# Expert steps from two tables, with the last batches' routing placed among them

**Trace summary.** The page is one execution under the profiler, slowest core; times in us unless marked ns, Lnnn a source line. Parts: engine busy times, 40 slices in busy tenths (PEclk is TensorE's granted clock), DMA queues, the critical chain, the costliest instruction groups (busy, mean ns, idle before and its releaser), DMA issues. The chain is left out here.

```text
span 1730.9 us, 35421 instructions
## 1 busy us (share of the span) xinstructions
PE 1306.8 (75%) x11164; PEld 845.1 (49%) x11165; DVE 1042.8 (60%) x3056; ACT 801.7 (46%) x1366; POOL 863.5 (50%) x1275
## 2 busy tenths in 40 slices
PE   4773399928988888835997278788899976957486
PEld 3663399912333333325997123333455545724364
DVE  3675155439888878514553577766766525759765
ACT  1552033212666666721332057676555547634374
POOL 3267355515435555643554567666644305456252
PEclk9985699955999999957999579998999998988798
DMA  6111122255223333014222200000000000000001
GB/s 182 39 38 49 48 68 67 63 156 108 69 69 79 80 83 81 22 61 114 67 67 83 71 1 1 1 1 1 2 2 2 2 1 1 2 0 1 1 1 49
DMA packets 86933, 79.32 MB, mean 46 GB/s; under 512 B 12031, under 2 KB 76799, under 8 KB 86496
## 3 DMA queue, kind: packets, MB, share of 16 engines
q1 hardware_dynamic: 76114, 56.63, 12.6%
q0 software_dynamic: 8704, 17.97, 3.1%
q10 hardware_dynamic: 1980, 3.00, 0.8%
HBM read 46.07 MB, written 31.48 MB: 45 GB/s over the span
## 5 line engine op out<-in xcount | busy, mean ns | idle before, releaser
L1342 ACT ACTIVATE grp_pt<-ps 128x1024 f32<-128x1024 f32 (+2 forms) x320 | 244.6, 799 | 218.2 <-PE ps L1419 139.9
L2316 DVE TENSOR_REDUCE soft_mx<-ps 128x2 f32<-128x1024 f32 (+3 forms) x256 | 201.3, 818 | 51.2 <-PE ps L2119 50.3
L973 POOL DMA_INDIRECT products<-moe_product,moe_rows_in x144 | 154.8, 1075 | 153.0 <-DVE moe_product L1054 147.4
L1997 ACT ACTIVATE arena<-ps 128x768 f32<-128x768 f32 (+1 forms) x192 | 167.0, 881 | 90.4 <-PE ps L2152 87.9
L993 ACT ACTIVATE moe_hid<-ps 128x512 f32<-128x512 f32 x144 | 86.0, 597 | 251.8 <-PE ps L1016 250.3
L1895 POOL TENSOR_SCALAR_AFFINE_SELECT arena<-arena 128x256 f32<-128x256 f32 (+1 forms) x192 | 92.5, 484 | 142.2 <-ACT arena L1997 141.4
L1439 PE MATMUL ps<-grp_pt,grp_vpad 128*32 128x160 f32 (+4 forms) x2048 | 146.7, 395 | 17.3 <-POOL grp_pt L1284 17.1
L1016 PE MATMUL ps<-moe_rT,moe_W_now 128*128 128x128 f32 x1152 | 157.2, 280 | 0.9 <-issue 0.9
L826 POOL DMA_INDIRECT sorted_rows<-route_row,route_target x128 | 126.8, 991 | 46.1 <-issue 30.0
L1016 PEld LDWEIGHTS ps<-moe_rT,moe_W_now 128*128 128x128 f32 x1152 | 143.6, 196 | 3.9 <-issue 3.8
L1284 POOL TENSOR_SCALAR_AFFINE_SELECT grp_pt<-grp_pt 128x256 f32<-128x256 f32 (+1 forms) x192 | 106.6, 564 | 75.8 <-ACT grp_pt L1342 74.8
(11 more groups left out here) (360 smaller groups left out, 2851.7 us busy)
## 6 DMA issues: line engine op xcount, KB each, us to landing
moe_rows_in<-sorted_rows SPq DMA_DIRECT2D x144, 65.0 KB, 1.8
arena<-products SPq DMA_DIRECT2D x32, 256.0 KB, 4.4
soft_kst<-soft_scratch_k SPq DMA_DIRECT2D x32, 192.0 KB
soft_scratch_q<-soft_parts SPq DMA_DIRECT2D x16, 192.0 KB, 2.8
soft_qst<-soft_scratch_q SPq DMA_DIRECT2D x32, 96.0 KB
soft_scratch_k<-soft_parts SPq DMA_DIRECT2D x14, 192.0 KB, 2.9
products<-moe_product,moe_rows_in POOLq DMA_INDIRECT x144, 2.4
x<-in_x SPq DMA_DIRECT2D x4, 512.0 KB, 7.1
```

The source lines that it names most:

```text
L973: pool.indirect_dma_start(k.products, bass.IndirectOffsetOnAxis(rows_in[:, u, DEST_COL:DEST_COL + 1].bitcast(U32), 0), product[:, u, :], N ...
L1342: act.activation(at.pair(pt[:, s % 2, :], pair, seg)[:, :, 0:w], ring[(chunks_before(m) + c) % 2][:, :, 0:w], ACT.Exp, scale=scale).then_i ...
L1997: act.activation(LATENT.pair(pt[:, s % 2, :], pair, seg)[:, :, 0:w], ring[second_turn(n, c) % RING3][:, :, 0:w], ACT.Exp, scale=scale).the ...
L2316: ins = dve.tensor_reduce(mx[:, tile, half, :, r], ring[first_turn(n, d) % RING3][:, :, at:at + keys], AX.X, ALU.max)
```

**Old kernel.**

| | us |
|---|---|
| median of 3 executions | 1735.41 |
| lowest to highest | 1733.73 to 1738.12 |
| profiled execution, own time | 1732.62 |
| profiled execution, span | 1730.9 |
| TensorE busy | 1306.8 (75%) |
| VectorE busy | 1042.8 (60%) |
| ScalarE busy | 801.7 (46%) |
| GpSimd busy | 863.5 (50%) |
| mean granted clock of TensorE | 0.878 |

**Computes.**

```python
x = x + linear_attention(layernorm(x))
x = x + ffn(layernorm(x), Wr, W1, W2)      # experts, first layer
x = x + softmax_attention(layernorm(x))    # causal, 16 heads
x = x + ffn(layernorm(x), Wr, W1, W2)      # experts, second layer
x = x + grouped_attention(...); x = x + dense_ffn(x)
x = x + token_mixer(x); x = x + dense_ffn(x)

def ffn(h, Wr, W1, W2):                    # E = 8 experts, F = 512
    g = softmax(h @ Wr)
    top2_w, top2_idx = top_k(g, 2)
    top2_w = top2_w / sum(top2_w, -1)
    hid = relu(einsum('bsh,ehf->bsef', h, W1))
    out = einsum('bsef,efh->bseh', hid, W2)
    return sum(take(out, top2_idx) * top2_w, axis=2)
```

**Patch.** The expert steps of a layer are divided over two tables. The early table is made from batches 0 to 4 in the first layer and 0 to 5 in the second, and names 32 (40) tiles that these batches fill; the rest table names the other steps. The attention stage scatters those batches alone; the scatters of the others and all of batch 7's routing are issued between the expert steps on each engine. The fills of the region ends stand between two groups of fetches. In the second layer W1 and W2 lie in the score stacks of the softmax attention and are loaded within its last batch. The products are read back in eight transfers on two queues, with four semaphores. Semaphores are cleared by ranges, the barrier after it is of semaphores only, and the attention and expert stages end without GpSimd's drain.

```diff
     def clear(self):
-        for sem in self.sems:
-            self.nc.gpsimd.sem_clear(sem)
-        self.nc.all_engine_barrier()
-
-    def block(self):
+        free = sorted(sem.num for sem in self.sems)
+        first = 0
+        for i, num in enumerate(free):
+            if i + 1 == len(free) or free[i + 1] != num + 1:
+                self.nc.gpsimd.sem_clear(range(free[first], num + 1))
+                first = i + 1
+        self.nc.all_engine_barrier(sem_only=True)
+
+    def block(self, drain_pool=True):
         self.ctx.callback(self.clear)
-        return self.ctx.enter_context(self.nc.Block(self.name))
+        return self.ctx.enter_context(self.nc.Block(self.name, no_gpsimd_drain=not drain_pool))
...
@@ linear_attention
-    STEP_COUNT = B + 4
+    STEP_COUNT = B + 3
...
-        return 0 <= m < B
+        return 0 <= m < B - 1
...
-        block = st.block()
+        block = st.block(drain_pool=False)
...
             load_weights(sp, io, weights.W1, weights.W2, weights.loaded)
             route.fill_idle(sp)
-            route.fill_ends(sp)
...
             for n in range(2, STEP_COUNT):
                 if routed(n - 2):
                     route.power(pool, n - 2)
-                if routed(n - 4):
+                if 0 <= n - 4 < route.full:
                     route.number(pool, n - 4)
                     for i in range(2 * T):
                         route.scatter(pool, n - 4, i)
...
-            route.table(dve)
+                if n == route.full + 4:
+                    route.early_table(dve)
...
@@ module
+BACK = [(0, 1), (1, 3), (3, 5), (5, 8)]
+GROUP_BACK = [q for q, (first, last) in enumerate(BACK) for _ in range(first, last)]
...
@@ Routing
+        self.sure = (full - 1) * 2 * T
...
+    def early_table(self, dve):
+        placed = self.placed[0:1, self.full % 2, :]
+        done, sure = self.early_tabled.sem, self.sure
+        dve.wait_ge(self.steps.sem, self.steps.at(self.full - 1, self.PLACED))
+        dve.tensor_copy(self.edge_i[:, 0, :], placed).then_inc(done, 1)
         dve.wait_ge(done, 1)
...
+        dve.tensor_scalar(self.capped[:, 0, :], self.starts[:, :], float(sure), None, ALU.min)
+        dve.tensor_scalar(self.capped[:, 1, :], self.ends[:, :], float(sure), None, ALU.min).then_inc(done, 1)
+        dve.wait_ge(done, 12)
+        dve.tensor_reduce(self.skip_f[:, :], self.skipped[:, :, :], AX.X, ALU.add).then_inc(done, 1)
+        dve.tensor_scalar(self.expert_of[:, 0:sure], self.expert_f[:, :], float(E - 1), None, ALU.min)
+        dve.tensor_tensor(self.taken_early[:, :], self.capped[:, 1, :], self.capped[:, 0, :], ALU.subtract).then_inc(done, 1)
+        dve.wait_ge(done, 14)
+        dve.tensor_tensor(self.tile_of[:, 0:sure], self.skip_f[:, :], self.k.steps[0:1, 0:sure], ALU.add).then_inc(done, 1)
+        dve.wait_ge(done, 15)
...
+    def rest_table(self, dve):
+        placed = self.placed[0:1, B % 2, :]
+        done, sure, after = self.rest_tabled.sem, self.sure, STEPS - self.sure
+        dve.wait_ge(self.steps.sem, self.steps.at(B - 1, self.PLACED))
+        dve.tensor_copy(self.fill_at[:, :], placed).then_inc(self.ends_set.sem, 1)
+        dve.tensor_scalar(self.last_edge_i[:, 0, :], placed, float(P - 1), None, ALU.add).then_inc(done, 1)
+        dve.wait_ge(done, 1)
...
+        dve.tensor_scalar(self.expert_of[:, sure:STEPS], self.late_expert_f[:, :], float(E - 1), None, ALU.min)
+        dve.tensor_reduce(self.late_skip_f[:, :], self.late_skipped[:, :, :], AX.X, ALU.add).then_inc(done, 1)
+        dve.wait_ge(done, 13)
+        dve.scalar_tensor_tensor(self.tile_of[:, sure:STEPS], self.late_skip_f[:, :], self.taken_early[0:1, 0:1], self.k.steps[0:1, 0:after],
+                                 ALU.add, ALU.add).then_inc(done, 1)
+        dve.wait_ge(done, 14)
...
@@ experts_routed
+    FULL = route.full
+    GE, GS = route.sure // RING, STEPS // RING
+    WOVEN, SENT = 2, 4
+    LAST = B - 1
...
-        block = st.block()
+        block = st.block(drain_pool=False)
...
+
+        def read_back(eng, s):
+            for q, (first, last) in enumerate(BACK):
+                src = k.products[(s * B + first) * S:(s * B + last) * S, :].rearrange("(j p) f -> p j f", p=P)
+                eng.dma_start(k.back[:, s, first * T:last * T, :], src).then_inc(k.came_back[q], 16)
...
-            if not weights:
-                load_weights(sp, io, W1, W2, loaded)
-            if left_over:
-                route.fill_ends(sp)
-            route.all_filled(sp)
-            for m in range(B - route.depth, B):
+            for m in range(FULL - route.depth, FULL):
                 route.gone(sp, m)
-            sp.wait_ge(route.tabled.sem, 12)
...
+            with sp.Fori(0, GE - 1) as g:
+                for u in range(RING):
+                    fetch(g, u)
+            route.fill_ends(sp)
+            for u in range(RING):
+                fetch(GE - 1, u)
+            route.all_filled(sp)
+            for m in range(B - route.depth, B):
+                route.gone(sp, m)
+            sp.wait_ge(route.rest_tabled.sem, route.REST_STEPS)
+            with sp.Fori(GE, GS) as g:
+                for u in range(RING):
+                    fetch(g, u)
             hold(sp, left.sem, left.at(STEPS - 1))
-            for n in range(B):
-                for s in range(2):
-                    src = k.products[(s * B + n) * S:(s * B + n + 1) * S, :].rearrange("(j p) f -> p j f", p=P)
-                    sp.dma_start(k.back[:, n, s, :, :], src).then_inc(k.came_back[n], 16)
+            read_back(sp, 0)
...
-            for m in left_over:
-                route.power(pool, m)
-                route.number(pool, m)
-                for i in range(2 * T):
-                    route.scatter(pool, m, i)
+            waiting = [(m, i) for m in range(FULL, B) for i in range(2 * T)]
+
+            def scatter():
+                m, i = waiting.pop(0)
+                if i == 0:
+                    route.number(pool, m)
+                route.scatter(pool, m, i)
...
-            ahead(pool, [(2, send), (0, confirm)])
+
+            scatter()
+            route.power(pool, LAST)
+            for _ in range(4):
+                scatter()
+            for s in range(-2, SENT * RING):
+                send((s + 2) // RING, (s + 2) % RING)
+                if s % 3 != 2 and waiting:
+                    scatter()
+                if s >= 0:
+                    confirm(s // RING, s % RING)
+            with pool.Fori(SENT, GS - 1) as g:
+                for u in range(RING):
+                    send(g, u + 2)
+                    confirm(g, u)
+            for u in range(RING):
+                if u + 2 < RING:
+                    send(GS - 1, u + 2)
+                confirm(GS - 1, u)
...
+            route.apply(act, LAST)
+            for s in range(WOVEN * RING):
+                relu(s // RING, s % RING)
+                if s == 0:
+                    route.repeat(act, LAST)
+                if s == 1:
+                    route.copy_xT(act, LAST, ps_route[0])
+                if s == 4:
+                    route.exponent(act, LAST)
+            with act.Fori(WOVEN, GS) as g:
+                for u in range(RING):
+                    relu(g, u)
+            act.wait_ge(left.sem, left.at(STEPS - 1))
+            read_back(act, 1)
...
+            pe.wait_ge(loaded.sem, 16 * (E + 1))
+            pe.wait_ge(route.early_tabled.sem, route.EARLY_STEPS)
+            turn(0, 0)
+            turn(0, 1)
+            hidden(0, 0)
+            for s in range(WOVEN * RING):
+                turn((s + 2) // RING, (s + 2) % RING)
+                hidden((s + 1) // RING, (s + 1) % RING)
+                project(s // RING, s % RING)
+                if s == 0:
+                    route.turn(pe, LAST, ps_route[0])
+                if s == 2:
+                    route.gate(pe, LAST, ps_route[1])
+                if s == 6:
+                    route.rank(pe, LAST, ps_route[0])
+            with pe.Fori(WOVEN, GE - 1) as g:
+                for u in range(RING):
+                    turn(g, u + 2)
+                    hidden(g, u + 1)
+                    project(g, u)
+            pe.wait_ge(route.rest_tabled.sem, route.REST_STEPS)
...
+            route.stats(dve, LAST)
+            dve.wait_ge(loaded.sem, 16 * (E + 1))
+            for s in range(-2, WOVEN * RING):
+                copy_rows((s + 2) // RING, (s + 2) % RING)
+                copy_W1((s + 2) // RING, (s + 2) % RING)
+                if s >= 0:
+                    weigh(s // RING, s % RING)
+                if s == 3:
+                    route.read_logits(dve, LAST, ps_route[1])
+                    route.choose(dve, LAST)
+                if s == 6:
+                    route.gates(dve, LAST)
+                if s == 7:
+                    route.aim(dve, LAST, ps_route[0])
+                if s == 9:
+                    route.rest_table(dve)
+            with dve.Fori(WOVEN, GS - 1) as g:
```

(129 more changed lines are left out.)

78 lines of the change are left out of this document (26 added, 52 removed).

**Forecast.** TensorE was taken to bound the expert steps but to stand idle before them in both layers. The sum 35 + 36 - 20 + 12 + 7 = 70 us gave 1665 us, expected between 1643 and 1692 us.

**After the run.** Run time went down by 3.1%.

The changed kernel takes 1682.82 us (median of 4, 1681.40 to 1683.43) against 1736.53 us of the kernel before, measured beside it: a ratio of 0.9691, with a 95% interval of 0.9674 to 0.9708, or 53.7 us less. The profiled execution spans 1679.6 us (before 1730.9), at a mean granted TensorE clock of 0.893 (before 0.878).

The account below looks back on a forecast made before the run.

Parts of the forecast that it names:

- The read-back: After each layer's expert steps: 16 transfers took 11.4 us to issue; eight on two queues save about 6 us a layer, 12 in all.
- The start of the first layer: First layer's expert steps start near 164 us in place of 199.2, as the stage ends with batch 4's last scatter: 35 us gained.
- The 10.7 us between last scatter and first transpose: Ahead of the first layer's steps: 6 to 8 us of it stay with ranged clears and no drain.
- The start of the second layer: Second layer's steps start near 762 us, not 798.5, with weights loaded early and routing woven in: 36 us gained.
- What the steps give back: Inside both layers' expert steps: woven work on GpSimd, VectorE, the fetches and TensorE costs 10 us per layer, 20 in all.
- VectorE's chain: Within the expert steps: the chain from logits to table, 8.2 us, stalls copies and weighing; no separate cost given.
- the fills: Within the expert steps: eight end fills interrupt the fetches; no separate cost given.
- GpSimd's backlog: Expert steps: GpSimd falls behind for some 20 steps; at worst starves the ring, 144 steps grow 0.55 us each, 1744 us.
- the routing matmuls: Within the expert steps: TensorE gets these matmuls in addition; no separate cost given.
- Clears and barriers elsewhere: Outside the other terms: cheaper clears and barriers save an estimated 7 us.

**Why the prediction was right in time, and which term of its sum was not.**

The main cause of the 53.7 us is the housekeeping: with clears by ranges, barriers of semaphores only, no GpSimd drain and the read-back in eight transfers on two queues, and the old single table kept, the kernel took 1696.7 us against 1734.2, ratio 0.978, 37.5 us less. The read-back is 10.6 of these, shown by itself, and drains, single clears and full barriers are 26.9. The two tables, the woven routing and the early weights together add 14 to 16 us by the times. Beside the kernel with the housekeeping alone they start the steps 63.3 us sooner (34.5 and 28.8), but give back 41.2 in the steps and 4.1 in the attention. The traces alone give 19.9 (1699.5 to 1679.6), but the profiled execution of the housekeeping run lies 4.6 us above its median and that of the changed kernel 1.4 below, so the figure is known to a few us only. No run has the two tables without the housekeeping, nor the tables and the early weights apart, so this division holds for the order in which the parts were added.

Seen in the positions of the whole change, TensorE no longer stands idle ahead of the expert steps. Their first transpose comes 40.0 us sooner after the start of the execution in the first layer, and 38.8 us sooner after the attention's last add in the second. About half of that is given back inside the steps (23.8 and 17.0 us), the attention between loses 4.0, and the cheaper read-back and exits behind the steps bring another 16.6. The prediction had this chain and put the time at 1665 us; it is 1682.8, inside its range. The change is worth less than forecast, 53.7 against 70. In part that it fell inside was luck: the starts came out 7.8 us better than forecast, against a term 20.8 us too small and 4.0 us that no term had.

- **The start of the first layer** was put at 164 us; it is 159.2. The 10.7 us between last scatter and first transpose were expected to shrink to 6 to 8; they are 4.8. The mechanism was right, the gain 5 us larger than forecast.
- **The start of the second layer**: forecast 36 us gained, measured 38.8.
- **What the steps give back** is the term that failed: 10 us a layer, 20 in all, was forecast; it is 40.8. The prediction named VectorE's chain, the fills, GpSimd's backlog and the routing matmuls, but gave one estimate for all of them and didn't say what each would cost the steps. In the traces some 29 of the 40.8 us are TensorE standing still, in the first layer mostly in three stops of 3.6 us (VectorE makes the rest table), 7.7 us (eight fills stand 8.1 us in a row in SyncE's queue ahead of the next fetch) and 4.7 us (a fetch waits for the last scatter to land). The other 12 are the routing matmuls, about 2.5 us a layer, and work at the lower clock: the granted clock fell to between 0.72 and 0.83 in the 10 and 20 us windows behind the stops, and eight matmuls took 1.9 to 2.05 us right behind them, not 1.06. With the fills put between the fetches the kernel took 1669.5 us against 1683.1, and with the first layer's scatters issued in every step 1675.8, so the fills' order is worth 13.6 us and the scatters' pace 7.3. The two weren't run together, and each leaves the other's stop, so they needn't add up. VectorE's rest table was left as it is and wasn't tried by itself.
- **GpSimd's backlog** was named as the way to a slower kernel. It is real, since the first tile of the rest table waits 4.7 us for the last scatter, but it doesn't starve the ring: GpSimd more heavily loaded early made the kernel faster.
- **The read-back** was forecast at 12 us in all. With it alone in the kernel before the time fell by 10.6 us.
- **Clears and barriers elsewhere**, put at 7 us: the stretches behind the steps shrank by 16.6 us, about 6 more than the read-back explains, and that much the cheaper exits of the two expert stages bring, so the term came near its size. The stretch behind the second one, with five more stages in it, went from 769.7 to 769.0, which can't be told from noise.
- **What the prediction didn't have** is how the gain divides. It put all but 3 to 5 of its 71 us of earlier starts down to the tables, the woven routing and the early weights. With the housekeeping alone the steps already started 5.6 us sooner in the first layer and 10.0 in the second.
- **What the soft attention lost**, 4.0 us, was not foreseen: the weight load that was moved into it delays a small store of row maxima. With the load behind that store the stretch is back at 392.5 us, though the time of the kernel, 3.7 us less, doesn't settle it beyond its intervals. The Trainium skill, page "DMA: Bandwidth & Descriptors", section "Issuing engines are not separate DMA queues", says that DMAs issued by the scalar, sync or gpsimd engine run on the same 16 DMA engines and interleave. The trace agrees: the store came from ScalarE's queue and the load from SyncE's, and store and reload stood 6.8 us apart in place of 1.5.

That section of the Trainium skill also says that issuing on several engines saves only the time to initiate the DMAs, which is usually small beside the transfer. The read-back agrees with the first half: the last issue of the first layer ended 5.2 us after the first in place of 11.4, and the next stage began 5.6 us sooner. For the second the measurement decides: 16 issues took 11.4 us of the 14.8 between last product and next stage, where one transfer takes 4.4 us from issue to landing. That the eight transfers are larger and fewer has a part in this that wasn't tried apart.

**What to carry to other kernels.**

Before work is woven into a dense stage to fill an idle gap ahead of it, price the exit of the stage itself: here GpSimd's drain, the clears one by one and the full barriers cost 26.9 us, more than the 14 to 16 that the reordering netted on top. When work is woven in, look at each in-order queue for the longest row of foreign work, not at the average per step: eight short DMAs in a row between two fetches cost 13.6 us over two layers more than the same eight, each behind a fetch. A bulk load moved into "free" time should stay clear of any small store and reload on the chain: here the stretch around one took 4.0 us longer, and lost that again when the load was put behind the store.

**What the runs showed of the hardware.**

- With GpSimd's drain, single clears and full barriers the next stage's first fetch went out 8.7 us after the last scatter, without them after 2.5 us (they weren't tried apart). Without them other engines entered the stage behind the soft attention while GpSimd had four scatters still to issue.
- TensorE was dense at a granted clock of 1.00 (2.4 GHz), stood still for 3.6 us while VectorE made the rest table, and its next eight matmuls took 2.05 us in place of 1.06, at a granted clock of 0.50, the lower level of 1.2 GHz. Behind a stop of 1.4 us the granted clock stayed at 1.00 and the eight took 1.13.
- 4 MB of loads drew up to 325 GB/s (692 to 700 us), and within them a store of 24 rows took over 6 us until its reload could start; with the load behind it, 1.5 us, and in a run without any load there 3.6.
